# One gated cross-attention and mixture-of-experts block: expert down products on masked stationaries, normalisations moved to ScalarE, two buffers for the shared rows, gathers earlier

### What does this kernel compute?

```python
x = x + tanh(g_xattn) * xattn(layernorm(x), ctx)          # x: (4, 512, 256); linear attention, 16 heads
def ffn(x):                                               # H = 128, E = 8 experts, 512 selected tokens
    sh = ln(silu(x @ sw1.T + sb1) * (x @ sw2.T + sb2))    # all 2048 tokens
    shared_out = sh @ sw3.T + sb3
    x_moe = x[index_b, index_t]                           # 512 rows are gathered
    s, e = sigmoid(x_moe @ sg_w.T + sg_b), sigmoid(x_moe @ eg_w.T + eg_b)
    top1 = argmax(e + exp_bias); w = softmax([s, e[top1]])
    z = ln(silu(x_moe @ ew1 + eb1) * (x_moe @ ew2 + eb2)) # for the expert top1
    expert_out = z @ ew3[top1].T + eb3[top1]
    return shared_out.at[index_b, index_t].set(shared_out[index] * w[0] + expert_out * w[1])
x = x + tanh(g_ffn) * ffn(layernorm(x))
```

### What does the change do?

The transposed hidden rows of a tile are multiplied by four masks, one for each pair of experts (a row's column is kept only where its expert is in that pair), and the four masked stationaries, three terms each, add up in a single PSUM bank; one reading for each of the pair's two experts is then scaled by the row's parity and summed with the bias. The masks are made by four small products of the transposed one-hot rows with a pair selector. GpSimd's halvings of the down parts and ScalarE's picks of them go; the hidden rows' picks stay. The normalisations (shared, last batch, gathered, expert) are done by ScalarE with a scale and a bias that GpSimd prepares. Shared rows and output rows have two buffers, and the down products of batches 2 and 3 go to banks 6 and 7. GpSimd issues the gathers of x1 before the last batch's normalisation is prepared, and the order of work on all engines is changed.

```diff
--- before
+++ after
@@ buffers
-        sh, yo = (kf[:, n, :].rearrange("p (t d) -> p t d", t=T) for n in (2, 3))
+        sh2 = (kf[:, 2, :].rearrange("p (t d) -> p t d", t=T), kTf[:].rearrange("p k (n d) -> p (k n) d", d=D))
+        yo2 = (kf[:, 3, :].rearrange("p (t d) -> p t d", t=T), qTf[:].rearrange("p k (n d) -> p (k n) d", d=D))
...
@@ TensorE
+            def expert_mask(j):
+
+                if j == 0:
+                    pe.wait_ge(pair_ready, 1)
+                if j < 2:
+                    pe.wait_ge(yo_ready, 2 * NB - 1 + j)
+                else:
+                    pe.wait_ge(mask_ready, j - 1)
+                pe.matmul(bank[6 + j % 2][:], pair_bf[:, j, :], eb_st[:, 0:256].bitcast(BF16), start=True, stop=True)\
+                    .then_inc(pe_mask, 1)
...
             def expert_down(t):
-                pe.wait_ge(zTm_ready, t + 1)
+                pe.wait_ge(zTm_ready, 2 * t + 2)
+                if t < 2:
+                    pe.wait_ge(mask_ready, 3 + t)
+                else:
+                    pe.wait_ge(y_done, t - 1)
                 for j in range(EP):
-                    u = EP * t + j
-                    if down_before[u] is not None:
-                        before, jb = down_before[u] // EP, down_before[u] % EP
-                        if jb < 2:
-                            pe.wait_ge(y_pick, 4 * before + 2 * jb + 2)
-                        else:
-                            pe.wait_ge(y_part, 4 * before + 2 * jb - 2)
-                    elif t and j == 0:
-                        pe.wait_ge(h_pick, 4 * MT)
-                        pe.wait_ge(h_part, 4 * MT)
-                    mm3(down_bank[u][:], cut(zTm2, ALL, t % 2), cut(ew2, ALL, KD * EP + j), True, True)\
-                        .then_inc(pe_ym, 1)
-                    if j == 1 and t + 1 < MT:
-                        z_expert_t(t + 1)
+                    last = mm3(down_bank[t % 2][:], cut(zTm2, ALL, t % 2, j), cut(ew2, ALL, KD * EP + j), j == 0, j == EP - 1)
+                last.then_inc(pe_ym, 1)
...
             pe.wait_ge(xgT_ready, KD)
             pe.wait_ge(ew_lo, EC)
-            for j in range(2):
+            for j in range(EP):
+                if j >= 2:
+                    pe.wait_ge(yo_ready, 2 + j - 1)
                 expert_up(0, j)
+            pe.wait_ge(hz_ready, 2 * NB)
+            ffn_down(2, 6)
+            z_t(NB - 1)
+            pe.wait_ge(gate_added, 1)
             pe.wait_ge(oh3_ready, 1)
-            bank7_bf = bank[7][:].bitcast(BF16)
+            bank5_bf = bank[5][:].bitcast(BF16)
             for t in range(MT):
-                last = pe.transpose(bank7_bf[0:3 * E, t * P:(t + 1) * P], oh3[:, t, :, :].rearrange("p r e -> p (r e)"),
+                last = pe.transpose(bank5_bf[0:3 * E, t * P:(t + 1) * P], oh3[:, t, :, :].rearrange("p r e -> p (r e)"),
                                     ident_bf[:])
             last.then_inc(pe_oht, 1)
-            ffn_down(NB - 1)
+            expert_up(1, 0)
             pe.wait_ge(parts, 10)
             pe.wait_ge(ohT_ready, 1)
             expert_bias(0)
-            for j in range(2, EP):
-                pe.wait_ge(yo_ready, 2 * NB + 1 + j - 2)
-                expert_up(0, j)
-                expert_bias(j - 1)
-            expert_up(1, 0)
-            expert_bias(MT - 1)
-            for j in range(1, EP):
-                expert_up(1, j)
-            pe.wait_ge(ebs_ready, MT)
+            expert_up(1, 1)
+            ffn_down(NB - 1, 6)
+            expert_bias(1)
+            expert_up(1, 2)
+            expert_bias(2)
+            expert_up(1, 3)
+            expert_bias(3)
+            for j in range(2):
+                expert_mask(j)
             z_expert_t(0)
-            for t in range(MT):
-                if t + 2 < MT:
-                    for j in range(EP):
-                        expert_up(t + 2, j)
-                expert_down(t)
+            for j in range(EP):
+                expert_up(2, j)
+                if j < 2:
+                    expert_mask(2 + j)
+            expert_down(0)
+            z_expert_t(1)
+            for j in range(EP):
+                expert_up(3, j)
+            expert_down(1)
+            z_expert_t(2)
+            expert_down(2)
+            z_expert_t(3)
+            expert_down(3)
...
@@ ScalarE
+            def z_norm(b):
+
+                act.wait_ge(rs3_ready, b + 1)
+                if b:
+                    act.wait_ge(pe_zt, b)
+                for t in range(T):
+                    act.activation(zn[:, t, :], hz[:, t, :], ACT.Identity, bias=nr3[:, t:t + 1], scale=rs3[:, t:t + 1])\
+                       .then_inc(zn_ready, 1)
+
+            def last_rows():
+
+                act.wait_ge(last_ready, 1)
+                act.wait_ge(pe_xt, 4 * NB - 2)
+                for t in range(T):
+                    act.activation(xn[:, t, :], x1[:, (NB - 1) * T + t, :], ACT.Identity, bias=nr_cur[:, t:t + 1],
+                                   scale=rs_cur[:, t:t + 1]).then_inc(last_xn_ready, 1)
+
+            def gathered_norm():
+
+                act.wait_ge(rsg_ready, 1)
+                act.wait_ge(yo_ready, 2)
+                for t in range(MT):
+                    last = act.activation(xgn[:, t, :], xg[:, t, :], ACT.Identity, bias=nrg[:, t:t + 1], scale=rsg[:, t:t + 1])
+                last.then_inc(xgn_ready, 1)
...
             gate_sigmoid(1, 1)
             z_evac(0)
             gate_sigmoid(2, 0)
             gate_sigmoid(2, 1)
+            shared_evac(0)
+            last_rows()
+            z_norm(1)
             rows_hi(NB + 3)
-            shared_evac(0)
             z_evac(1)
             gate_sigmoid(3, 0)
             gate_sigmoid(3, 1)
-            shared_evac(1, (0,))
-            z_evac(2)
-            shared_evac(1, (1,))
-            shared_evac(NB - 2)
+            z_norm(2)
+            gathered_norm()
+            shared_evac(1)
             for k in range(KD):
...
+            def expert_mask(j):
+                act.wait_ge(pe_mask, j + 1)
+                act.activation(mask[:, j, :], bank[6 + j % 2][:], ACT.Copy).then_inc(mask_ready, 1)
...
+            def expert_norm(t):
+                act.wait_ge(rsm_ready, t + 1)
+                if t >= 2:
+                    act.wait_ge(pe_ztm, t - 1)
+                act.activation(znm[:, t % 2, :], hzm[:, t % 2, :], ACT.Identity, bias=nrm[:, t:t + 1], scale=rsm[:, t:t + 1])\
+                   .then_inc(znm_ready, 1)
...
@@ VectorE
+            def expert_masked(t):
+
                 i = t % 2
-                dve.wait_ge(rsm_ready, t + 1)
+                if t == 0:
+                    dve.wait_ge(mask_ready, EP)
+                dve.wait_ge(pe_y, 2 * (NB - 2) + 2 * i + 2)
                 if t >= 2:
-                    dve.wait_ge(pe_ztm, t - 1)
-                dve.tensor_scalar(znm[:, i, :], hzm[:, i, :], nmm[:, t:t + 1], rsm[:, t:t + 1], ALU.add, ALU.mult)\
-                   .then_inc(znm_ready, 1)
+                    dve.wait_ge(pe_ym, t - 1)
+                m = mask[:, :, t * P:(t + 1) * P]
+                dve.wait_ge(zm_hi, t + 1)
+                dve.tensor_tensor(zTm2[0][:, i, :, :], bc4(zhm[:, i, :].bitcast(F32)), m, ALU.mult).then_inc(zTm_ready, 1)
+                dve.wait_ge(zlm_ready, t + 1)
+                dve.tensor_tensor(zTm2[1][:, i, :, :], bc4(zlm[:, i, :].bitcast(F32)), m, ALU.mult).then_inc(zTm_ready, 1)
...
             def combine(t):
-                select(t, lambda j: down_bank[EP * t + j], pe_ym, ebs[:, t, 2 * H:2 * H + D], acc_y, y_part,
-                       part_y, y_half, y_sum).then_inc(f_step, 1)
-                dve.wait_ge(f_step, t + 1)
+                b = down_bank[t % 2]
+                dve.wait_ge(pe_ym, t + 1)
+                dve.wait_ge(par_ready, 1)
+                dve.scalar_tensor_tensor(fin[:, t, :], halves(b)[:, 0, :], par[:, t, 0:1], ebs[:, t, 2 * H:2 * H + D],
+                                         ALU.mult, ALU.add).then_inc(y_step, 1)
+                dve.wait_ge(y_step, 2 * t + 1)
+                dve.scalar_tensor_tensor(fin[:, t, :], halves(b)[:, 1, :], par[:, t, 1:2], fin[:, t, :],
+                                         ALU.mult, ALU.add).then_inc(y_step, 1)
+                dve.wait_ge(y_step, 2 * t + 2)
+                dve.sem_inc(y_done, 1)
                 dve.wait_ge(base_ready, t + 1)
-                dve.scalar_tensor_tensor(fin[:, t, :], acc_y[:, 2 * (t % 2), :], cw[:, 0, t:t + 1], base[:, t, :],
+                dve.scalar_tensor_tensor(fin[:, t, :], fin[:, t, :], cw[:, 0, t:t + 1], base[:, t, :],
                                          ALU.mult, ALU.add).then_inc(fin_ready, 1)
-            for t in range(MT):
-                expert_hidden(t)
-                if t == 2:
-                    combine(0)
-                expert_norm(t)
+            expert_hidden(0)
+            expert_swiglu(0)
+            shared_out(NB - 1, 6)
+            expert_hidden(1)
+            expert_swiglu(1)
+            expert_masked(0)
```

(139 more changed lines are left out.)

195 lines of the change are left out of this document (94 added, 101 removed).

### What does the profiler show before the change?

One profiled execution on the slowest core, in us unless ns is written; L12 is line 12 of the kernel. 1 busy time (PEld: TensorE's weight loads), 2 busy tenths in 40 slices (PEclk: granted clock), 3 DMA queues, 4 the chain that ended last, 5 costly groups with the idle time before them and its releaser, 6 DMA issues.

```text
span 223.4 us, 4674 instructions
## 1 busy us (share of the span) xinstructions
PE 179.9 (81%) x1732; PEld 137.6 (62%) x1732; DVE 163.2 (73%) x371; ACT 116.3 (52%) x223; POOL 144.5 (65%) x160
## 2 busy tenths in 40 slices
PE   0596999998999889999995499575789999984900
PEld 0485674886658766587744399474676577852700
DVE  2667456999269991798559957969792577897990
ACT  3339787494666757576676404433534554643300
POOL 1076599998989849854864833672310668697861
PEclk9999999999999999999999679996958999999695
DMA  6999300063001910035200002160702511000011
GB/s 148 319 355 325 151 3 3 1 198 135 3 0 25 353 44 0 0 46 189 94 1 0 0 4 92 40 218 23 250 36 94 192 45 48 0 0 23 1 35 37
DMA packets 14224, 19.75 MB, mean 88 GB/s; under 512 B 1256, under 2 KB 11624, under 8 KB 14208
## 3 DMA queue, kind: packets, MB, share of 16 engines
q1 hardware_dynamic: 13312, 17.86, 24.4%
q0 software_dynamic: 608, 1.58, 2.2%
q10 hardware_dynamic: 288, 0.11, 0.2%
HBM read 11.16 MB, written 6.82 MB: 80 GB/s over the span
## 4 chain that ended last, share of the span: by engine, by line
PE 44%; DVE 35%; issue 6%; ACT 6%; DMA 4%; POOL 3%; SPq 0%; DVEq 0%; ACTq 0%; POOLq 0%
PE bank L356 9%; DVE at L1002 9%; PE bank L358 8%; PE bank L357 8%; PE bank L419 3%; PE bank L423 3%; PE bank L435 3%; PE bank L411 3%; DVE at L1005 3%; DVE ctx_lo L893 2%; DMA ctx_sb<-in_ctx_t 2%; DVE ctx_sb L1208 2%; PE bank L403 2%; DVE ctx_sb L1197 2%; DMA scratch_sh<-kf 1%
## 5 line engine op out<-in xcount | busy, mean ns | idle before, releaser
L1002 DVE RECIPROCAL at<-at 128x512 f32<-128x512 f32 x8 | 26.8, 3349 | 9.7 <-ACT at L709 9.7
L726 ACT ACTIVATE qf<-bank,cols_sb 128x512 f32<-128x512 f32 x24 | 14.8, 692 | 10.4 <-PE bank L411 10.4
L1286 POOL TENSOR_TENSOR xnT_lo<-full,xnT_hi 128x512 fp32r<-128x512 f32 x10 | 13.0, 1322 | 6.3 <-ACT full L677 6.3
L1352 POOL TENSOR_TENSOR ctx_lo<-kf_sum,ctx_hi 128x512 fp32r<-128x512 f32 x4 | 5.2, 1292 | 18.0 <-ACT ctx_hi L790 18.0
L1293 POOL TENSOR_TENSOR ews_lo<-ew_st,ews_hi 128x512 fp32r<-128x512 f32 x12 | 16.0, 1362 | 0.7 <-POOL xn L1279 0.7
L720 ACT ACTIVATE kf<-bank 128x512 f32<-128x512 f32 x24 | 12.7, 600 | 5.1 <-PE bank L403 5.1
L435 PE MATMUL bank<-qf,kvd 128*32 128x512 f32 x128 | 14.6, 595 | 0.3 <-issue 0.3
L356 PE MATMUL bank<-ews_hi,kT_hi 128*128 128x512 f32 x32 | 14.2, 445 | 0.2 <-DVE kf L1115 0.2
L356 PE MATMUL bank<-ctx_hi,wk_hi 128*128 128x512 f32 x16 | 7.6, 473 | 7.8 <-DVE ctx_lo L893 7.8
L356 PE MATMUL bank<-wo_hi,ctx_hi 128*128 128x256 f32 x32 | 10.4, 324 | 4.3 <-DVE ctx_lo L893 4.3
L357 PE MATMUL bank<-ews_hi,kT_lo 128*128 128x512 f32 x32 | 13.4, 419 | 0.0
(11 more groups left out here) (236 smaller groups left out, 644.0 us busy)
## 6 DMA issues: line engine op xcount, KB each, us to landing
ew_st<-in_ew SPq DMA_DIRECT2D x4, 768.0 KB, 4.9
scratch_x<-xs SPq DMA_DIRECT2D x4, 512.0 KB, 4.3
scratch_sh<-kf SPq DMA_DIRECT2D x4, 512.0 KB, 3.0
out<-kf SPq DMA_DIRECT2D x4, 512.0 KB, 3.4
xs<-in_x SPq DMA_DIRECT2D x1, 1536.0 KB, 11.5
ctx_sb<-in_ctx_t SPq DMA_DIRECT2D x3, 512.0 KB, 5.3
x_cur<-xs SPq DMA_DIRECT2D x3, 512.0 KB, 5.9
ctx_sb<-in_ctx_t SPq DMA_DIRECT2D x2, 256.0 KB, 5.3
```

What stands on the lines that cost most here:

```text
L726: act.activation(qf[:, j, :], bank[2 + g][:], ACT.Relu, bias=col(C_BF)).then_inc(qf_act, 1)
L1002: dve.reciprocal(at[:, c, :], at[:, c, :]).then_inc(rden_ready, 1)
L1286: pool.tensor_tensor(pair[1][:, m, :], full[:, m, :], pair[0][:, m, :].bitcast(F32), ALU.subtract)\
```

### How long did it take before?

| | |
|---|---|
| time, median of three runs | 224.53 us |
| the profiled execution | 225.19 us, span 223.4 us |
| TensorE busy | 179.9 us (81%), 1732 matmuls |
| VectorE busy | 163.2 us (73%) |
| GpSimd busy | 144.5 us (65%) |
| ScalarE busy | 116.3 us (52%) |
| chain that ended last | TensorE 44%, VectorE 35%, issue 6%, ScalarE 6%, DMA 4%, GpSimd 3% |

### What happened to the run time?

The kernel now needs 8.3% more time.

The changed kernel takes 243.88 us (median of four executions, 241.49 to 244.98), the kernel before 225.03 us beside it: a ratio of 1.083, with a 95% interval of 1.0762 to 1.0895. It is 8% slower; 218.5 us, faster, had been predicted. The profiled execution took 241.49 us.

The account below looks back on a forecast made before the run. The prediction took VectorE to set the end from about 190 us on. Its terms, -7.5 - 2 + 3.5 = -6 us, took 224.5 to 218.5 us, range 212 to 223.5.

Parts of the forecast that it names:

- busy time taken off VectorE shortens the end: VectorE from about 190 us on: net 2.5 us less per tile, three of four tiles counting, so -7.5 us.
- two masked products: VectorE, per tile: two added masked products of 128x512, sized by two such operations that took 1.29 us.
- a combine: VectorE, down selection: two readings of one bank, put at 1.4 us with its last step, instead of 3 to 5.
- the last tile's chain: Last tile: more steps before the mask, then twelve matmuls in one bank before anything can be combined; +3.5 us.
- the store wait: ScalarE's 2.97 us wait for the shared rows' store ends with a second buffer; 2 us of gain kept upstream.
- The other side: ScalarE holds every normalisation in order, TensorE waits; expert products ending 8 us later would give 227 us; slower 0.10.

### Why was the prediction wrong?

**The cause of the slowdown is the order of the work in the queues.** With all operations of the change kept and three orders mended (tile 0's gate, normalisation and transposed rows ahead of bias and mask copies on ScalarE, each next tile's transpose ahead of a tile's down products on TensorE, and GpSimd's gathers where they were), the kernel took 228.55 us instead of 243.88. Against the kernel before beside it, the loss falls from 18.9 us to 3.4 (by the ratios, from 8.3% to 1.8%). The largest single step is tile 0's place in the queues: 9.2 us, from 237.79 to 228.55, measured with the other two orders already mended. The transposes alone gave 4.7 us, GpSimd's order alone 5.2, both together 6.1, and masks built earlier with tile 0's gate ahead of the bias copies but its normalisation behind them 6.5, so the pieces overlap and aren't to be added up.

**How it loses.** ScalarE runs in the order written. In the changed kernel tile 0's gate, ready at 181.39 us, ran at 186.28, behind bias copies that waited for TensorE. Its transposed rows, in the bank from about 191 us, were copied at 197.18, behind two mask copies that waited 3.66 and 1.59 us for products which TensorE runs between the up products of tile 2. So ready work of the first tile stood behind copies that waited, three of them for later tiles, and tile 1's gate and VectorE's order (idle 5.29 and 6.36 us for the two gates) stood behind it in turn. The Trainium skill says in TensorE: Matmul & The Clock Gate, in the section on the array of 32x32 blocks, that the queues of ScalarE and VectorE are strict FIFO, and that TensorE can pull weight loads ahead of matmuls in flight. The trace agrees, with those 4.9 and some 6 us of waiting by ready work.

**Wrong step: "busy time taken off VectorE shortens the end" (-7.5 us).** VectorE was busy 24.6 of the 27 us from 190 to 217 us, and the forecast took that for the limit. With only the masked down products put into the kernel before, and each next tile's transpose ahead of a tile's down products, it was busy 19.9 us there, 4.75 less, and the kernel took 224.71 us, 0.998 of the time before (0.9934 to 1.0021). The single costs were sized well: two masked products mostly took 0.69 and 0.68 us against 1.29 forecast for both, a combine mostly three times 0.48 against 1.4. What failed is the passage from work to time. Each tile is a chain across engines (sum, gate, statistics, normalisation, transpose, copies, mask, down products, combine). In that kernel the masked rows delay tile 0's first down product from 188.50 to 191.65 us and the last gate from 202.30 to 204.20; from there to the last sum it needs 13.8 us instead of 16.0. It gives 1.9 us away in front, where the freed time should have shown, and wins 2.2 in the last tile's chain, for which the forecast had 3.5 us more. The total alone would not decide it: by the forecast's terms this part was worth 4.75 - 3.5 = 1.3 us, and the interval allows 1.5. But the kernel with the whole change and the three orders mended says the same: VectorE was busy 144.6 us in all instead of 163.2, and the time was 1.8% longer, not shorter. The Trainium skill says in Perfetto Trace Analysis, in Identifying the Most-Contended Engine, to optimise first the engine of highest occupancy (TensorE and DMA it judges by other measures); here 4.75 us off VectorE bought nothing that was measurable. Its section Optimization Strategy says to find the gaps on an engine and what releases them; VectorE's 5.29 and 6.36 us of waiting for the first two gates are such gaps.

**Right in part: the store wait (-2 us).** A second buffer for the shared rows was to end ScalarE's wait for their store. That wait is gone from the chain, and in the profiled execution the expert products began 2.0 us earlier, at 162.95 instead of 164.97 us. But their start moves from kernel to kernel where nothing ahead of it was changed: their first row in TensorE's timeline (162.60 us here, 164.62 in the kernel before) stands between 162.60 and 164.67 us in the profiles of six kernels without the wait, and between 164.24 and 166.04 in three with it. By the means of these, about 1 us of the 2 is borne out. It was given back at once: VectorE waited 2.77 us for tile 0's bias copy, tile 0's hidden sum ended at 181.39 instead of 177.94 us, and then came the gate's wait.

**Mis-sized: the last tile's chain (+3.5 us).** The forecast expected the last tile to need longer, with the masked rows and twelve products before anything can be combined. From the last gate to the last sum it took 17.2 us instead of 16.0, so +1.3. With the three orders mended it took 12.6 us (208.30 to 220.88), 3.4 less than before the change, so what it grew by in the changed kernel came from the order too. The longer chain at the end was not what cost the time; the last gate itself came 15.35 us late (217.65 instead of 202.30).

**The other side was named, and too small.** The prediction saw ScalarE hold every normalisation in order and priced that at 8 us, 227 us in all. Its reason was the work that ScalarE has to do. But ScalarE was busy only 4.38 of 10 us between 190 and 200 us: its queue was blocked, not full, and it passed its wait on: VectorE waited 6.36 us for tile 1's gate, and GpSimd 8.35 us for the statistics that follow it. Nor did the prediction look at where the change puts the transposes: with the masked down products alone they are worth the whole loss of 9 us (233.99 against 224.71). Leaving out the mask products and copies entirely gave 7.0 us (236.89), so the masks' own cost was not the main cause either.

**What stays open.** The mended kernel is still 1.8% (1.0% to 2.6%) slower than the one before, while the masked products alone, with the transposes ahead, are even. The rest, normalisations on ScalarE and the new place of the routing and the late shared down products, was not taken apart, and which of them costs the 3.4 us isn't known. The trace points to the front: in the mended kernel TensorE runs tile 0's first bias product at 179.06 us instead of 171.93, behind an up product of tile 1 that waited 2.62 us for ScalarE's picks, so VectorE waits 4.08 us for its copy and tile 0's gate is 5.0 us late. No kernel moved that product. Nor was tile 0's move split into its parts on ScalarE and on TensorE.

### What carries over to other kernels?

Before counting what a change takes off the busiest engine, write down, for the first tile and for one in the middle, when each operation's input is ready and what stands before it in its engine's order: each copy that waits for another engine delays all that is written behind it. An engine that is 90% busy can still be one that only follows a chain; ask whether its rows wait for a releaser each time round, and whether the chain per tile gets shorter. And when twelve products become one group that waits for one late operand, put the next tile's short transpose ahead of it.

### What did the runs show of the hardware?

After some of its waits TensorE ran slower for a while. In the changed kernel, tile 1's twelve down products, which follow others without a gap, took 2.8 us (212.28 to 215.09); tile 2's, after the wait of 5.14 us, took 5.3 (220.50 to 225.76), in steps of 0.43 us instead of 0.23. From 217 to 235 us the mean granted clock is 0.72, a mixture of the two levels of 1.2 and 2.4 GHz, against 0.99 in the last stretch shown of the kernel before. So that wait cost more than itself: some 2.4 us on top of 5.1. The six up products ahead of the third mask product ran in steps of 0.43 us too (191.36 to 193.92 us, after waits of 2.89 and 1.07 us); at 0.23 a step they would have taken some 1.2 us less (an estimate from these steps), which is a part of ScalarE's 3.66 us of waiting for that product. It did not follow every wait: in the mended kernel, after one of 3.29 us, eleven of tile 2's twelve products ran in steps of 0.23 us (from 212.89 us to the last at 215.22).

VectorE's sum of 128x256 (L1241) took 2.23 us at 203.88, beside a gather of GpSimd's (203.55, 0.96 us) and its 128x512 sum (204.52, 1.30 us), and 0.43 us at 180.50, where GpSimd was idle. That may be a part of the 5.2 us which GpSimd's old order gave by itself; it is only argued, since that run moved order and overlap together.
